# Landmark attention: a six-round matrix inverse on 128x128 tiles, and on 64x64 tiles

### Which function is being tuned?

```python
def iterative_inv(mat, n_iter=6):
    m = mat.shape[-1]
    I = jnp.eye(m, dtype=mat.dtype)
    K = mat
    denom = jnp.max(jnp.sum(K, axis=-2), axis=-1)[:, :, None, None]
    V = jnp.swapaxes(K, -1, -2) / denom
    for _ in range(n_iter):
        KV = jnp.matmul(K, V)
        V = jnp.matmul(0.25 * V, 13 * I - jnp.matmul(KV, 15 * I - jnp.matmul(KV, 7 * I - KV)))
    return V
...
kernel1 = jax.nn.softmax(jnp.einsum('bhnd,bhmd->bhnm', Q, K_l), axis=-1)
kernel2 = jax.nn.softmax(jnp.einsum('bhmd,bhkd->bhmk', Q_l, K_l), axis=-1)
kernel3 = jax.nn.softmax(jnp.einsum('bhmd,bhnd->bhmn', Q_l, K), axis=-1)
SV = jnp.matmul(jnp.matmul(kernel1, iterative_inv(kernel2)), jnp.matmul(kernel3, V))
out = jnp.transpose(SV, (0, 2, 1, 3)).reshape(b, n, c) @ w_proj
```

### What does the change do?

The landmark stage is rewritten.

- The inverse works on each head's own 64x64 matrix: two products, at tile positions (0, 0) and (64, 64), take the place of one on the 128x128 tile, and only the 64 columns of the matrix plus the 8 of z are streamed.
- A round is written with two products: with W = 7A - 15 - A A (A A by a product on the kept 7A, scaled by 1/49) the product of A with [A z] gives [B u], and the product of W with [B u] is the second one; VectorE then forms 3.25 [A z] + the product. That is 12 steps j for each group.
- ScalarE copies [B u] in each round, VectorE does two operations a round for each group (as before), on 64 and on 72 columns a pair, GpSimd subtracts on 64 columns a pair. The diagonal copy of K and the steps z0T, z0, z6T go, and w is written beside K.
- The S3 and S1 logits use 64 of the 128 rows for each product, two products to a step in two banks; their maxima are taken over both banks at once. Head order in the buffers changes with it.
- The work of a batch is spread over three loop bodies before and during its inverse (stats to v two bodies ahead, the softmaxes one ahead) and one after it, so there are 19 bodies for 18. PSUM is divided into 2 single banks `F` and 2 double banks `D`.

```diff
-    INV = 3 * ROUNDS
-    front = ("stats", "norm", "xT", "qk", "v", "means", "S3", "K3T", "S1", "sum1", "kc", "csum", "wT", "w", "S1T")
-    back = ("z6T", "z6", "outT", "y", "post")
-
-    AUX = {(0, 1): ["z0T", "stats", "z6T"], (1, 0): ["z6"], (1, 1): ["norm", "z0"], (2, 1): ["xT", "outT"],
-           (3, 0): ["qk"], (3, 1): ["means"], (4, 0): ["y"], (5, 0): ["v"],
-           (5, 1): [("S3", 0), ("S3", 1), "post"], (6, 0): [("S3", 2)], (6, 1): [("K3T", 0), ("S3", 3)],
-           (7, 1): [("S3", 4)], (8, 0): [("S3", 5)], (8, 1): [("K3T", 1)], (9, 0): [("S3", 6), ("S3", 7)],
-           (10, 0): [("S1", 0)], (10, 1): ["kc"], (11, 0): [("K3T", 2), ("S1", 1)],
-           (11, 1): [("K3T", 3), ("sum1", 0)], (12, 0): ["csum"], (12, 1): [("S1", 2), ("sum1", 1)],
-           (13, 0): ["wT"], (13, 1): [("S1", 3), ("sum1", 2), "w", ("S1T", 0)], (14, 1): [("sum1", 3)],
-           (15, 0): [("S1T", 1)], (16, 0): [("S1T", 2)], (17, 0): [("S1T", 3)]}
+    INV = 2 * ROUNDS
+    early = ("stats", "norm", "xT", "q", "k", "v", "means")
+    front = ("S3", "K3T", "S1", "sum1", "kc", "csum", "wT", "w", "S1T")
+    back = ("z6", "outT", "y", "sums", "post")
+
+    AUX = {0: ["outT"], 1: [("S3", 0)], 2: ["y"], 3: [("S3", 1)], 4: ["sums"], 6: [("S3", 2)], 7: ["post"],
+           8: [("K3T", 0)], 9: [("S3", 3)], 10: ["stats"], 11: [("S1", 0)], 13: ["kc", ("K3T", 1), ("sum1", 0)],
+           14: ["csum", ("sum1", 1)], 15: [("S1", 1)], 16: ["wT", "norm"], 17: ["w", ("sum1", 2)],
+           18: [("S1T", 0), ("sum1", 3)], 19: ["xT"], 20: ["q"], 21: ["k"], 22: [("S1T", 1), "means"], 23: ["v"]}
...
+        ahead = 2 if step[0] in early else 1 if step[0] in front else -1 if step[0] in back else 0
+        return 0 <= n + ahead < BATCHES
...
-        G = [bank(f"G{g}", [128, 2, 512]) for g in range(2)]
-        F = [bank(f"F{i}", [128, 512]) for i in range(4)]
-
-        emptied_by = {"z6T": "act", "z0T": "act", "z6": "dve", "z0": "dve", "outT": "act", "xT": "act", "qk": "act", "y": "act",
-                  "v": "act", "S3": "act", "K3T": "act", "S1": "dve", "csum": "dve", "wT": "act", "w": "dve", "S1T": "act"}
-        R = Turns(stage, "F", 4, [(s, emptied_by[s[0]]) for s in STEPS if s[0] in emptied_by])
-        of = lambda step: F[R.slot(step)]
-        full, read = [sem(f"G{g}_full") for g in range(2)], [sem(f"G{g}_read") for g in range(2)]
-        e_done = [sem(f"E{g}_done") for g in range(2)]
+        G = [bank(f"G{g}", [128, 512]) for g in range(2)]
+        F = [bank(f"F{i}", [128, 512]) for i in range(2)]
+        DD = [bank(f"D{i}", [128, 2, 512]) for i in range(2)]
...
                 def inverse(n, g, j):
 
                     if j == 0:
-                        pe.wait_ge(diagonal_done, n + 1)
-                    wait(pe, read[g], INV * n + j)
-                    r, s = (j - 1) // 3, (j - 1) % 3
...
+                        wait(pe, bu_done[g], ROUNDS * n)
+                        wait_apart(pe, *SR.emptying(n + 1, ("w",)), core.pe_passed)
+                    elif j % 2:
+                        wait_apart(pe, az_done[g], ROUNDS * n + (j + 1) // 2, core.pe_passed)
+                    else:
+                        wait_apart(pe, bu_done[g], ROUNDS * n + j // 2, core.pe_passed)
+                    left, right = (KW, KW) if j == 0 else (AZ, AZ) if j % 2 else (Wm, BU)
                     for q in range(4):
-                        p = 4 * g + q
-                        A = AZ[:, p, 0:128]
-                        if j > 0 and s == 2:
-                            out, lhsT, rhs = G[g][:, q // 2, q % 2 * 144:q % 2 * 144 + 144], Dm[:, p, :], AZ[:, p, :]
-                        else:
-                            out = G[g][:, 0, q * 128:q * 128 + 128]
-                            lhsT, rhs = (Kbd[:, p, :], Kbd[:, p, :]) if j == 0 else (A, A) if s == 0 else (A, C[:, p, :])
-                        ins = pe.matmul(out, lhsT, rhs, start=True, stop=True)
+                        for a in range(2):
+                            ins = pe.matmul(groups(G[g])[half(a), q, :], left[half(a), 4 * g + q, 0:MARKS],
+                                            right[half(a), 4 * g + q, :], start=True, stop=True,
+                                            tile_position=(64 * a, 64 * a))
                     ins.then_inc(full[g], 1)
...
+                        if kind == "z6":
+                            wait(pe, *R.last(k, step))
+                            pe.wait_ge(bu_done[0], ROUNDS * n)
+                            wait_apart(pe, bu_done[1], ROUNDS * n, core.pe_passed)
+                            for p in range(PAIRS):
+                                for a in range(2):
+                                    ins = pe.matmul(out[half(a), HD * p:HD * p + HD], Wm[half(a), p, :],
+                                                    BU[half(a), p, MARKS:WIDE], start=True, stop=True,
+                                                    tile_position=(64 * a, 64 * a))
+                            ins.then_inc(R.filled, 1)
...
-                            ins = pe.matmul(out[:, 0:SEQ + MARKS], qlm[:, 2 * p:2 * p + 2, :], kk[:, :], start=True, stop=True)
+                            for a in range(2):
+                                ins = pe.matmul(out[:, a, 0:SEQ + MARKS], qlm[half(a), 2 * i:2 * i + 2, :], kk[half(a), :],
+                                                start=True, stop=True, tile_position=(64 * a, 0))
...
-                            if j > 0 and (j - 1) % 3 == 2:
-                                eng.wait_ge(full[g], INV * n + j + 1)
-                                both = G[g][:, :, 0:288].rearrange("p b (q f) -> p b q f", q=2)
-                                dest = AZ[:, 4 * g:4 * g + 4, :].rearrange("p (b q) f -> p b q f", b=2)
-                                if j == INV - 3:
-                                    copy(spaced(zx[:, 2 * g:2 * g + 2, :]), both[:, :, :, 128:144])
-                                    ins = copy(dest[:, :, :, 0:128], both[:, :, :, 0:128])
-                                else:
-                                    ins = copy(dest, both)
-                                ins.then_inc(read[g], 1)
+                            if j % 2:
+
+                                eng.wait_ge(w_done[g], ROUNDS * n + (j + 1) // 2)
+                                first = MARKS if j == INV - 1 else 0
+                                copy(BU[:, 4 * g:4 * g + 4, first:], groups(G[g])[:, :, first:], 1.0 / 28.0)\
+                                    .then_inc(bu_done[g], 1)
...
                             if j == 0:
                                 dve.wait_ge(invd_done, n + 1)
+                                wait(dve, *SR.emptying(k, ("z6",)))
                                 dve.wait_ge(full[g], INV * n + 1)
-                                dve.scalar_tensor_tensor(AZ[:, at, 0:128], src, 7.0, over(invd[:, at], 128),
-                                                         ALU.mult, ALU.mult)\
-                                    .then_inc(read[g], 1)
-                            elif (j - 1) % 3 == 0:
-                                dve.wait_ge(e_done[g], ROUNDS * n + r + 1)
+                                dve.scalar_tensor_tensor(AZ[:, at, :], groups(G[g]), 7.0, over(invd[:, at], WIDE),
+                                                         ALU.mult, ALU.mult).then_inc(az_done[g], 1)
+                            elif j % 2:
+                                dve.wait_ge(e_done[g], ROUNDS * n + (j + 1) // 2)
                                 dve.wait_ge(full[g], INV * n + j + 1)
-                                dve.scalar_tensor_tensor(C[:, at, :], src, 1.0 / 49.0, E[:, at, :], ALU.mult, ALU.add)\
-                                    .then_inc(read[g], 1)
-                            elif (j - 1) % 3 == 1:
+                                dve.scalar_tensor_tensor(Wm[:, at, :], groups(G[g])[:, :, 0:MARKS], -1.0 / 49.0, E[:, at, :],
+                                                         ALU.mult, ALU.add).then_inc(w_done[g], 1)
+                            else:
                                 dve.wait_ge(full[g], INV * n + j + 1)
-                                dve.scalar_tensor_tensor(Dm[:, at, :], src, -0.25 / 7.0, matrix(W("thirteen_quarters")[:, :], 4),
-                                                         ALU.mult, ALU.add).then_inc(read[g], 1)
+                                dve.scalar_tensor_tensor(AZ[:, at, :], AZ[:, at, :], 3.25, groups(G[g]),
+                                                         ALU.mult, ALU.add).then_inc(az_done[g], 1)
...
+                                                               AZ[half(a), :, MARKS:WIDE], 3.25,
+                                                               src[half(a), 0:HD * PAIRS].rearrange("p (k f) -> p k f", f=HD),
+                                                               ALU.mult, ALU.add)
...
-                            if j % 3 == 0 and j < INV:
-                                pool.wait_ge(read[g], INV * n + j + 1)
```

(120 more changed lines are left out.)

216 lines of the change are left out of this document (110 added, 106 removed).

### Where does the old version spend its time?

How to read it: one execution, slowest core, us unless ns; L and a number is a source line. 1 busy time by engine, 2 the same in 40 slices (tenths; PEclk the granted TensorE clock), 3 DMA queues, 4 the chain that set the end, 5 groups by cost and what they waited for, 6 DMA issues and landing times. The chain is left out here.

```text
span 3145.5 us, 48565 instructions
## 1 busy us (share of the span) xinstructions
PE 2639.5 (84%) x15352; PEld 1661.7 (53%) x15352; DVE 1774.8 (56%) x4636; ACT 1227.0 (39%) x2219; POOL 762.3 (24%) x751
## 2 busy tenths in 40 slices
PE   6679999999999979999567777699975777779998
PEld 4437878878888864444234444344432444434443
DVE  7656666666665744544466665576655666622211
ACT  3324443443534424444144455233313454533332
POOL 2233444444444420000312121000012121110000
PEclk9899999999999989999778888899987888889999
DMA  1010000000000000000121211000011211200000
GB/s 48 7 38 1 2 2 2 1 1 2 1 2 1 1 14 1 0 0 0 51 83 60 70 68 49 14 1 1 1 37 69 75 64 62 74 1 7 7 7 7
DMA packets 57720, 73.11 MB, mean 23 GB/s; under 512 B 6616, under 2 KB 44696, under 8 KB 57040
## 3 DMA queue, kind: packets, MB, share of 16 engines
q1 hardware_dynamic: 26768, 54.67, 4.8%
q10 hardware_dynamic: 29952, 14.95, 1.7%
q0 software_dynamic: 832, 1.21, 0.2%
HBM read 53.51 MB, written 16.25 MB: 22 GB/s over the span
## 5 line engine op out<-in xcount | busy, mean ns | idle before, releaser
L1938 POOL TENSOR_TENSOR L1a_less_7A<-attention_weights,L1a_7A_and_z 128x512 f32<-128x512 f32 x192 | 242.0, 1273 | 299.8 <-ACT L1a_7A_and_z L1743 203.8
L314 PE MATMUL L3f_G<-L3f_hidden,ffn_weights 128*128 128x512 f32 x512 | 227.2, 597 | 12.6 <-DVE L3f_hidden L449 12.6
L1388 DVE TENSOR_REDUCE L3a_neg_max<-L3a_R 128x4 f32<-128x1024 f32 x128 | 154.9, 1220 | 111.9 <-PE L3a_R L1141 98.3
L1388 DVE TENSOR_REDUCE L2a_neg_max<-L2a_R 128x4 f32<-128x1024 f32 x128 | 155.0, 1220 | 110.8 <-PE L2a_R L1141 99.4
L1629 PE MATMUL L1a_G<-L1a_7A_and_z 128*128 128x128 f32 x1536 | 207.7, 280 | 10.0 <-ACT L1a_7A_and_z L1743 9.8
L1629 PEld LDWEIGHTS L1a_G<-L1a_7A_and_z 128*128 128x128 f32 x1536 | 192.1, 193 | 36.4 <-ACT L1a_7A_and_z L1743 18.4
L1845 DVE SCALAR_TENSOR_TENSOR L1a_C<-L1a_G,L1a_less_7A 128x512 f32<-128x512 f32 x192 | 131.5, 691 | 138.4 <-POOL L1a_less_7A L1938 84.5
L1629 PE MATMUL L1a_G<-L1a_C,L1a_7A_and_z 128*128 128x128 f32 x1536 | 201.5, 278 | 2.2 <-DVE L1a_C L1845 2.0
L1629 PE MATMUL L1a_G<-L1a_7A_and_z,L1a_D_quarter 128*128 128x144 f32 x1280 | 186.9, 290 | 16.9 <-DVE L1a_D_quarter L1849 16.8
L1629 PEld LDWEIGHTS L1a_G<-L1a_C,L1a_7A_and_z 128*128 128x128 f32 x1536 | 189.8, 192 | 16.2 <-DVE L1a_C L1845 6.7
L1629 PEld LDWEIGHTS L1a_G<-L1a_7A_and_z,L1a_D_quarter 128*128 128x128 f32 x1280 | 170.9, 191 | 43.1 <-DVE L1a_D_quarter L1849 29.0
(11 more groups left out here) (445 smaller groups left out, 5451.2 us busy)
## 6 DMA issues: line engine op xcount, KB each, us to landing
L2a_q_stack<-L2a_scratch SPq DMA_DIRECT2D x96, 96.0 KB
L2a_k_stack<-L2a_scratch SPq DMA_DIRECT2D x96, 96.0 KB
L3a_q_stack<-L3a_scratch SPq DMA_DIRECT2D x96, 96.0 KB
L3a_k_stack<-L3a_scratch SPq DMA_DIRECT2D x96, 96.0 KB
L2a_scratch<-L2a_parts ACTq DMA_DIRECT2D x18, 384.0 KB, 4.0
L3a_scratch<-L3a_parts ACTq DMA_DIRECT2D x18, 384.0 KB, 4.1
ffn_weights<-in_L1f_w SPq DMA_DIRECT2D x2, 1024.0 KB, 6.8
ffn_weights<-in_L3f_h SPq DMA_DIRECT2D x2, 1024.0 KB, 7.4
```

Of the source, the lines that this page charges most:

```text
L314: ins = pe.matmul(G[b][0:it.rows, :], w, hid[:, items[src].buffer, :], start=j == 0, stop=j == len(it.deep) - 1)
L1388: dve.tensor_reduce(nmax[:, b, c // 4, c % 2, at:at + 4], src, AX.X, ALU.max, negate=True).then_inc(R.emptied(step), 1)
L1938: pool.tensor_tensor(E[:, 4 * g:4 * g + 4, :], matrix(W("fifteen")[:, :], 4), AZ[:, 4 * g:4 * g + 4, 0:128], ALU.subtract)\
```

### How fast was the old version?

| | |
|---|---|
| median of 3 runs | 3148.09 us (3144.36 to 3148.14) |
| the profiled execution, its span | 3145.5 us |
| landmark stage, start of its first and last inverse products (L1629) | 259.7 and 1148.2 us |
| of the span: TensorE, VectorE, ScalarE, GpSimd busy | 84%, 56%, 39%, 24% |
| granted TensorE clock over the whole span | 0.923 |

### Did it help?

Run time went down by 6.5%.

The changed kernel takes 2941.18 us (median of 4, 2938.35 to 2946.18), the kernel before 3146.23 us in the same comparison (median of 4). The ratio is 0.9352, with a 95% interval of 0.9339 to 0.9366: 205 us less. The forecast was 348 us less (2800 us), and 2941 us lies above its range.

The account below looks back on a forecast made before the run. No engine alone fills more than about 30 us a batch, so the chain of an inverse round bounds it: 33.5 us a batch for 55.5; 16 x 22 = 352 us off, some 8 back, giving 2800 us, range 2700 to 2890.

Parts of the forecast that it names:

- TensorE bounded the stage before: Landmark stage of the kernel before: TensorE sets the pace, busy 783.27 of 836.00 us, 94%, 52 us a batch.
- TensorE's work after: Landmark stage: with 36 product steps replaced by 24 on smaller tiles, TensorE falls to 27 to 32 us a batch.
- the product step on 64x64 tiles: Inverse: a step of sixteen records on tiles running beside each other takes 0.55 us, 24 steps 13 us a batch.
- The way to the other side: Inverse: 64x64 tiles do not overlap, 1.8 us a step, TensorE above 60 us a batch, near 3230 us; slower 0.03.
- The other engines: Per batch, VectorE falls from 35 to about 27 us, ScalarE to about 22; GpSimd's 12 subtractions halve.
- The chain of a round by itself: Inverse round, product, VectorE, ScalarE, product, VectorE: about 2.2 us of work, some 3 with the handovers.
- The sum of chain and shared queues: Two groups in in-order queues shared with softmax and norm work: 5 to 5.5 us a round, 33.5 us a batch.
- The loop's gap: Return to the loop's head: counted within the 33.5 us a batch, with no size of its own given.

Follow-up runs that it names:

- the run that gets there earlier: The changed kernel with the last of the four sum1 steps moved from place 18 to after xT in place 19: 2896.87 us, ratio 0.9218.

### Why was the prediction right in direction and wrong in size?

**What set the outcome.** The kernel became 205 us faster because the matrix inverse no longer fills TensorE: without softmax work beside it, the inverse of a batch fell from 42.8 to 19.8 us, and TensorE's share of the landmark stage from 94% to 79%. It did not gain the 350 us forecast because the softmax and norm work of the other batches, in the same in-order queues, does not hide behind the chain of the inverse. It lengthens a batch from 21.8 us (the inverse and a back part alone) to 41.7 us, and with the returns to the loop's head and the lower clock a batch in the loop takes 45.4; with the shorter first and last ones the mean is 42.7. With 5.7 us less of such work on VectorE a batch took 4.5 us less, 78% of the cut (2863.75 us in all, some 75 us less), although VectorE was idle for two fifths of the time.

**TensorE bounded the stage before: right.** It was busy 94% of it, and the 205 us are all in this stage (888.5 to 683 us). When the inverse's products of the changed kernel are done twice, TensorE is at 92% again and the kernel takes 3023.82 us.

**TensorE's work after: nearly right.** The forecast was 27 to 32 us a batch; it is 33.6 in a batch of straight code. The term that was mis-sized is the product step on 64x64 tiles, 0.65 us for 0.55, or 2.4 us a batch. The 32 ns a record that it rested on were right: with all products done twice the further sixteen records of a step took 0.50 us, 31 ns each, and a step behind which another one on 64x64 tiles comes takes 0.55. What the forecast left out is the change of tile shape to the step of another batch that mostly comes next, 0.10 us each time. The way to the other side (no overlap, 1.8 us a step) did not happen.

**The other engines: right.** VectorE 27.7 us a batch for 27. GpSimd's subtraction, forecast to halve, fell from 1.27 to 0.77 us. ScalarE fell to 19 us, further than the 22 forecast.

**The chain of a round by itself: right.** Some 3 us a round was the forecast; in the last inverse, where nothing else stood between its steps, a round took 3.04 us.

**The sum of chain and shared queues: wrong, the step that failed.** The prediction took 5 to 5.5 us a round, 33.5 us a batch with the loop's gap, since no engine alone fills more than 30. That is some 12 us above the 21.8 us of a batch whose inverse has only a back part beside it; in straight code, without any gap, the work of the other batches added 20. Mean shares of busy time say nothing about this: an engine that is idle 40% of the time can still have the wrong instruction in front. Near the end of a body VectorE left a finished product lying for 3.4 us behind a row sum that waited for ScalarE, which was at a copy; the wait of 2.6 us or so that this made for TensorE stands in each of eight loop bodies. One list entry moved there, with the same work, gave 2896.87 us, 42 us less. ScalarE's front work cut by 4.6 us a batch gave 2.3 us (2916.07 us).

Which share of the missing 140 us (2941 for 2800) each engine's queue has was not measured. The work that a batch of straight code has above the bare one is 15.3 us on TensorE (33.57 less 18.28), 15.7 on VectorE, 14.1 on ScalarE and 7.0 on GpSimd. TensorE's part of it stays open: half of its logit products and transposes left out in the loop took only 1.7 us a batch from it, at a lower clock, and changed nothing that could be measured (2937.66 us). Its products of the inverse done twice, 12 us a batch, cost 5.0 us, a smaller share than VectorE's 78%. GpSimd was not tested alone, but none of the waits that the profile lists for these eight bodies is a wait for it.

**The clock was not in the sum.** TensorE at 94% had the granted clock at 1.2 GHz for 38 us of the stage; at 79% with idle spells it was 116 us. That follows the idle spells: the clock fell from 1.00 to 0.50 after 3 us in which TensorE worked 0.72. The Trainium skill, TensorE: Matmul & The Clock Gate, Part 1, says that the throttled state is the default and that activity releases it; the trace agrees. With half of the front's products and transposes left out in the loop the granted clock went from 0.90 to 0.87, and the kernel took 2937.66 us, as before the cut. The time that the clock alone costs was not isolated, but it has a bound: at 1.2 GHz a product step takes 1.15 us for 0.65, less than twice as long, so the 78 us more at that clock can hold, by this estimate, at most 39 of the missing 140 us.

**The loop's gap: in the sum, but larger than read.** The 33.5 us a batch were said to hold it. With four bodies to an iteration for two, three returns fewer gave 2925.93 us, 14 us less (8 to 21 with the intervals), so a return costs about 4.7 us with what hangs on it, where TensorE's gap is 2.6 to 3.1.

### What carries over to other kernels?

When a change frees the engine that was full, the next limit need not be the next fullest engine; time the freed chain with and without the work that shares its queues (here the last inverse, 21.8 us, against a full batch, 41.7 us), and charge other work in the queues of the chain at a good part of its length (here 78% on VectorE, 50% on ScalarE), not at zero. Then look, at each step of the list, at what stands in front of the chain's own instruction and what that one waits for. The Trainium skill, TensorEngine Tiling (Array Packing), PSUM Bottleneck, warns that after a fourfold speedup of TensorE the copying out of PSUM may become the bottleneck. Here the engines that copy were not full (VectorE 62%, ScalarE 43% of the stage); their queues held the inverse back by the order of the work in them.

### What did the runs show of the hardware?

- Products on 64x64 tiles at (0, 0) and (64, 64), 72 float32 columns: sixteen records take 0.55 us when the next step is on such tiles too, 0.65 us when it has another tile shape; sixteen more in the same step take 0.50 us, 31 ns each. A change of tile shape costs some 0.10 us. The kernel before shows it as well: its step of eight 128-column records takes 0.89 us, and 0.98 where a step on 32-column tiles follows.
- Two float32 products on the upper and the lower 64 rows take as long as one alone: 0.81 and 0.80 us for 320 columns.
- Less work on TensorE can pay for itself in clock: with 225 records fewer in eight loop bodies, 14 us less by their lengths at the full clock, there were 27 us more at 1.2 GHz (98 for 71), and the busy time went down by only 5.4 us of 286.
- Doing all products of the inverse twice, 12 us a batch, cost 5.0 us a batch, and the clock stood higher (0.94 for 0.90).
- A return to the head of the hardware loop leaves TensorE 2.6 to 3.0 us without work, and in the run that gets there earlier 4.2 to 4.4 us at four of five returns.
